# First layer of a four-part network: long products split over slots, and the values' product with the probabilities stationary

## The chip, the core and the metric

The kernel runs on one core of a Trainium2 chip. The metric is the device time of one execution in microseconds (us), the median of several runs. The engines are PE (TensorE: matmuls and transposes, with its weight loads shown as PEld), DVE (VectorE), ACT (ScalarE), POOL (GpSimd) and SP (SyncE, which issues the DMAs). Each takes its instructions in program order and waits on semaphores.

## What is computed

x is 1024 rows (two sequences of 512) by 1024 columns, float32. Four layers follow each other; the change touches the first alone, a state-space block around an attention of 16 heads of 16 and a gated product with the context. Cut to what matters:

```python
y = jnp.einsum('blhc,hoc->bloh', x, W)                  # rat_read: 3 outputs of 256 (attention), 2 (mlp)
yn = (y - mu) * jax.lax.rsqrt(var + EPS)                # then gamma, beta
scores = jnp.einsum('bqhd,bkhd->bhqk', q, k) / np.sqrt(HD)
p = jax.nn.softmax(jnp.where(mask, scores, -1e30), axis=-1)
o = jnp.einsum('bhqk,bkhd->bqhd', p, v)
o_d = y @ wod_w.T                                       # rat_write: 256 outputs, 8 of a low rank
delta = jax.nn.softplus(delta_low @ du_w.T + du_b)
A_bar = jnp.exp(delta * A_neg)
h = hs * A_full + out * B_full                          # the new hidden state
mlp_out = jax.nn.silu(gate) * up                        # gate, up: 1024 wide, from the context
x = x + jnp.tanh(g) * layer(layernorm(x))
```

`rat_read`, attention and `rat_write` come first, then `rat_read`, gate, up and a second `rat_write`. The later layers are a mixture of experts, a cross attention and an fp8 feed-forward; they are not changed.

## The kernel before

The 1024 rows are eight tiles of 128 rows; tiles 0 to 3 are the first sequence, 4 to 7 the second. Each tile has an attention side (s = 0) and an mlp side (s = 1). Attention runs one head of one tile per *slot*: 128 slots, tile n has slots 16n to 16n + 15, and tile n sees the keys of the tiles of its sequence up to itself (1 to 4 blocks of 128).

The order of all work is written out by hand. `STAGES` (line 180) lists every other step with its side and its offset: step `(name, s, off, parts)` of tile n is issued in slot 16n + off, on every engine that has a function of that name. In a slot each engine first takes its attention steps and then the steps of `plan(slot)`, older tiles first. For head u, PE computes the scores (`scores`, slot u), turns the probabilities (`turn_probs`, slot u + 3) and multiplies with the values (`pv`, u + 4). DVE masks and takes the minimum (`mask_min`, slot u) and makes the low part of the turned probabilities (`low_probs`, u + 3). ACT makes the exponentials (`probs`, u + 1) and the high part (`high`, u + 3). Products with the probabilities are made in two float32r parts each, high and low.

`pv` (line 626) keeps V stationary, 16 or 32 columns (value and low part side by side), and moves 128 columns of probabilities, so its result comes out with the head's dimensions on partitions. ACT copies two heads at a time (`outputs`, line 463), and PE turns them back and adds the low part with a matmul against two stacked identities (`turn_back`, line 649), into the second half of bank 4. At a tile's end DVE divides by the sums (`finish`, line 852) into `att`, two slots after the last head's product.

All other products go round through three shared PSUM banks (5, 6, 7) in the order of the program: `writes` makes PE wait until the bank's last reader is done, `reads` makes the reader wait for the product. The steps that the change touches: `qkv` (queries, keys and values; PE line 577, DVE line 796), `y` (line 557), `gu0` and `gu1` (`gate_up`, line 697: for half 0 or 1 of 1024 columns first the gate, then the up product, both in one slot), with SiLU on ACT (line 514) and the product on DVE (`gated`, line 932) in the same slot; `od` on the mlp side (line 674: eight products of 376 columns in one slot), with ACT's copy and DVE's `ab` (line 863) in that slot; `state` (line 918: four operations of 128x768 on DVE).

A full float32 matmul is two instructions on PE, a transpose and a float32r matmul one. ACT loads a table (line 377) when a step needs a function that the loaded one lacks: SiLU, and Tanh for the decays, lie in other tables than the exponentials of the heads.

Of the kernel before, what the change touches and what calls it, by code (L numbers as in the profile page):

```python
# [60 lines left out]
def build(nc, a, out):  # L61
    ctx = ExitStack()
    with ctx:
# [24 lines left out]
        def end_stage():  # L88
# [47 lines left out]
        OT0 = [r0.take(f"OT{j}", [2 * HD0, 2, P], F32) for j in range(2)]  # L136
# [17 lines left out]
        att = Region(r0.at).take("att", [P, H], F32)  # L154
# [20 lines left out]
        back0 = r0.take("back0", [2 * HD0, HD0], F32)  # L175
# [4 lines left out]
        STAGES = [("stats", 0, -27, 1), ("rstd", 0, -26, 1), ("norm", 0, -25, 1), ("hT", 0, -24, 2), ("y", 0, -22, 2),  # L180
                  ("yst", 0, -21, 1), ("yrs", 0, -20, 1), ("yn", 0, -19, 1), ("ynT", 0, -18, 2), ("qkv", 0, -12, 2),
# [6 lines left out]
                  ("u", 1, 50, 1), ("decay", 1, 50, 1), ("A", 1, 51, 1), ("state", 1, 52, 1), ("newx", 1, 53, 1),  # L188
                  ("xst", 1, 54, 1)]
# [4 lines left out]
        def plan(slot):  # L194
            for n in range(NT):
                for name, s, off, nparts in STAGES:
                    if NH0 * n + off == slot:
                        for part in range(nparts):
                            yield name, s, n, part
# [4 lines left out]
        READERS = {"hT": 1, "y": 1, "ynT": 1, "qkv": 1, "qT": 1, "kT": 1, "yT": 1, "od": 2, "dl": 1, "z": 1, "gu0": 1, "gu1": 1,  # L204
# [2007 lines left out]
```

## Time and profile before

| quantity | value |
|---|---|
| median of 3 runs | 2815.05 us (2813.09 to 2815.21) |
| profiled execution | 2813.82 us |
| its span, first to last instruction | 2812.1 us |
| mean granted clock of TensorE over the span | 0.871 |
| first layer | up to 692.0 us of the span |

The page gives the busy time of each engine, the waits and the costliest groups of instructions. The granted clock is the share of TensorE's full clock that a stretch had. A wait is idle time of an engine, put down to what ended it. In the first layer the slots differ in length, since every sixteenth slot has the same steps beside its head, and the stretches below are cut at the first scores of tiles.

### The profile page before, as it was taken

Reading aid. Unit: us, or ns where it says so; the run is one execution under the profiler, and the core shown is the slowest. Engines: PE = TensorE matmul, PEld = TensorE weight load, DVE = VectorE, ACT = ScalarE, POOL = GpSimd, SP = SyncE. Lnnn points to the kernel's source line nnn. Section 1 sums busy time; section 2 is a strip of 40 time slices with the busy share of each in tenths; the row PEclk is TensorE's granted clock in tenths of the full one; section 3 lists DMA queues with packets and bytes.
Section 4 is the critical chain, followed back from the end, with each engine's and each line's share of the span. In section 5 each row is a group of like instructions: output and inputs, shape, how many; then the busy total and the mean of one; then the engine's idle time right before and its main releaser. Section 6 shows DMA issues by size and latency. Waiting matters only on the chain. (4 is left out here: it accounts for less than half of the span.)

```text
span 2812.1 us, 37019 instructions
## 1 busy us (share of the span) xinstructions
PE 2352.6 (84%) x12950; PEld 1864.8 (66%) x12950; DVE 2092.6 (74%) x3498; ACT 1633.1 (58%) x3463; POOL 557.7 (20%) x405
## 2 busy tenths in 40 slices
PE   5888788864399991899998999982689989889898
PEld 4655565642177771788886888871567768668686
DVE  3556555555288876899997999979877797886975
ACT  3566565652177771798887889974534344343432
POOL 1111111122200003011010010005443433433331
PEclk7588767776699995899998999995799999999999
DMA  8000000000555634000000000001000000000003
GB/s 302 1 1 1 1 1 1 1 1 2 202 211 186 221 116 168 8 1 2 1 1 12 1 1 1 1 32 40 27 19 19 19 16 19 20 19 19 16 12 120
DMA packets 33803, 129.62 MB, mean 46 GB/s; under 512 B 5354, under 2 KB 7427, under 8 KB 28948
## 3 DMA queue, kind: packets, MB, share of 16 engines
q1 hardware_dynamic: 29012, 110.48, 11.2%
q0 software_dynamic: 4608, 16.78, 1.5%
q8 instruction: 105, 1.72, 0.3%
q14 instruction: 78, 0.64, 0.1%
HBM read 161.33 MB, written 40.89 MB: 72 GB/s over the span
## 5 line engine op out<-in xcount | busy, mean ns | idle before, releaser
L1723 DVE CUSTOM_DVE_ANT_0 a_probs<-psum,mask 128x1024 f32<-128x1024 f32 x256 | 310.3, 1213 | 53.2 <-PE psum L1612 53.2
L1732 DVE TENSOR_TENSOR a_PT_lo<-psum,a_PT_hi 128x512 fp32r<-128x512 f32 x512 | 328.4, 682 | 14.4 <-ACT a_PT_hi L1529 14.4
L1529 ACT ACTIVATE a_PT_hi<-psum 128x512 fp32r<-128x512 f32 x512 | 276.6, 593 | 70.3 <-PE psum L1624 70.0
L1519 ACT ACTIVATE a_probs<-a_probs,a_smin 128x1024 f32<-128x1024 f32 x256 | 294.9, 1152 | 13.0 <-DVE a_smin L1723 13.0
L1624 PE MATMUL psum<-ident,a_probs 128*128 128x128 f32 x2048 | 276.4, 278 | 10.3 <-DVE a_PT_lo L1732 10.0
L1641 PE MATMUL psum<-a_PT_hi,a_V 128*64 128x256 f32 x1024 | 277.6, 299 | 1.4 <-DVE a_PT_lo L1732 1.4
L1624 PEld LDWEIGHTS psum<-ident,a_probs 128*128 128x128 f32 x2048 | 234.7, 142 | 57.3 <-issue 24.8
L1387 DVE TENSOR_TENSOR We_lo<-We_raw,We_hi 128x2048 fp32r<-128x2048 f32 x92 | 209.5, 2291 | 62.0 <-ACT We_hi L1223 61.9
L1887 POOL TENSOR_TENSOR f_v<-f_v,f_round 128x1024 f32<-128x1024 f32 x64 | 154.2, 2409 | 467.3 <-DVE f_v L2084 467.3
L1641 PE MATMUL psum<-a_PT_lo,a_V 128*32 128x256 f32 x1024 | 236.0, 279 | 0.0
L2037 PE MATMUL psum<-f_W1T_hi,f_DT_hi 128*128 128x512 f32 x448 | 187.8, 419 | 50.6 <-DVE f_W1T_lo L2051 50.6
L1223 ACT ACTIVATE We_hi<-We_raw 128x2048 fp32r<-128x2048 f32 x92 | 175.9, 1918 | 80.6 <-PE psum L1291 53.0
L1612 PE MATMUL psum<-a_kT,a_qT 128*128 128x512 f32 x512 | 179.0, 433 | 3.4 <-DVE a_qT L1712 1.3
L2006 PE MATMUL psum<-f_W0T_hi,f_XT_hi 128*128 128x512 f32 x448 | 180.3, 402 | 1.8 <-DVE f_W0T_lo L2051 1.8
L2037 PE MATMUL psum<-f_W1T_lo,f_DT_hi 128*128 128x512 f32 x448 | 180.7, 403 | 0.0
L2037 PE MATMUL psum<-f_W1T_hi,f_DT_lo 128*128 128x512 f32 x448 | 180.5, 403 | 0.0
L2006 PE MATMUL psum<-f_W0T_lo,f_XT_hi 128*128 128x512 f32 x448 | 175.1, 391 | 0.0
L2006 PE MATMUL psum<-f_W0T_hi,f_XT_lo 128*128 128x512 f32 x448 | 175.0, 391 | 0.0
L1927 ACT ACTIVATE f_v<-f_raw,f_inv 128x128 f32<-128x128 bf16 x512 | 156.3, 395 | 18.6 <-DVE f_inv L2081 18.6
L1990 PE MATMUL psum<-ident,f_v 128*128 128x128 f32 x512 | 79.5, 305 | 91.1 <-POOL f_v L1889 84.5
L1289 PE MATMUL psum<-We_hi,e_HT_hi 128*128 128x512 f32 x368 | 148.6, 404 | 0.0
L1959 ACT ACTIVATE f_DT_hi<-psum 128x512 fp32r<-128x512 f32 x56 | 33.5, 597 | 197.1 <-PE psum L2016 197.1
(292 smaller groups left out, 5545.4 us busy)
## 6 DMA issues: line engine op xcount, KB each, us to landing
We_raw<-in_we SPq DMA_DIRECT2D x92, 1024.0 KB
f_raw<-in_w SPq DMA_DIRECT2D x56, 256.0 KB, 2.6
e_hs<-e_slots SPq DMA_DIRECT2D x23, 512.0 KB, 3.4
e_results<-e_y SPq DMA_DIRECT2D x23, 512.0 KB, 2.7
X<-in_x SPq DMA_DIRECT2D x8, 512.0 KB, 7.4
out_x<-X SPq DMA_DIRECT2D x1, 4096.0 KB, 11.9
f_x<-out_x SPq DMA_DIRECT2D x8, 512.0 KB, 8.5
out_x<-f_x SPq DMA_DIRECT2D x8, 512.0 KB, 2.7
```

Source lines behind the costliest of these rows:

```text
L1223: act.activation(Wh[(j * NU + u) % RING][:], raw[:, 2 * u:2 * u + 2, :], ACT.Copy).then_inc(s_whi, 1)
L1387: dve.tensor_tensor(Wl[g % RING][:], raw[:, 2 * u:2 * u + 2, :], Wh[g % RING][:].bitcast(F32), ALU.subtract).then_inc(s_wlo, 1)
L1519: act.activation(Pb[:, w % NPB, :], Pb[:, w % NPB, :], ACT.Exp, scale=-1.0, bias=smin[:, n % 2, h:h + 1], accum_out=rsum[:, n % 2, h:h + 1 ...
L1529: act.activation(PTh[j][:, 4 * half:4 * half + 4, h % 2, :], bank[4 + half].rearrange("p (c q) -> p c q", q=P), ACT.Copy).then_inc(done, 1)
L1612: ins = pe.matmul(bank[2 * (u % 2) + half], qT[n % 2][:, h, :], kT[:, h // REP, 512 * half:512 * half + 512], start=True, stop=True)
L1624: ins = pe.transpose(bank[4 + half][:, c * P:c * P + P], Pb[:, w % NPB, cols], k.ident[:])
L1641: ins = pe.matmul(dst, vals, pt[q % 2][:, c].rearrange("p e q -> p (e q)"), start=c == 0 and pt is PTh, stop=last and pt is PTh)
L1723: dve.tensor_tensor_reduce(Pb[:, w % NPB, :], sc, mask[:, n % TB], -1.0, 3e38, ALU.add, ALU.min, smin[:, n % 2, h:h + 1]).then_inc(s_m, 1)
L1732: dve.tensor_tensor(PTl[j][:, c, h % 2, :], bank[4 + half].rearrange("p (c q) -> p c q", q=P), PTh[j][:, c, h % 2, :].bitcast(F32), ALU.su ...
L1927: ins = act.activation(v[i % 2][:, c, :], raw[i % 2][:, c, :], ACT.Copy, scale=inv[:, i % 2, c:c + 1])
L2006: pe.matmul(bank[t % 4], x[:, t, kc, :], w[:, kc, :], start=i == 0, stop=False)
L2037: ins = pe.matmul(o, DT[t % 2][x][:, c, :], W1[w][:, c, cols], start=i == 0 and f > 0, stop=i == len(steps) - 1)
```

## The change

Five things change, all in the first layer.

1. `pv` makes the turned probabilities stationary (128 columns) and moves V (32 or 16 columns). Rows of x are then the result's partitions, each head has 32 columns of bank 4, and `outputs`, `turn_back` and the tile `OT` go. `finish` copies the high parts, adds the low parts and multiplies by the inverse sums, one slot earlier; the next tile's first head waits until the adding is done (`s_os`).
2. `gu0` and `gu1` become `gate` and `up`, each in two halves, one half a slot; SiLU takes both halves in one step. `od` of the mlp side is cut into `oda` and `od`, four products each, in two slots. The two parts of `y` on the attention side and the two of `qkv` lie in two slots each.
3. On DVE `qkv` becomes `rope` and `vlo`, `state` becomes `state1` and `state2`, `ab` and `pos` (formerly `od` and `z`) stand a slot behind the products that they read.
4. All offsets are set anew. The attention side's preparation begins at -21 instead of -27, and the mlp side lies 3 to 7 slots later (`hT` 33 to 36, `xst` 54 to 61).
5. `att` moves onto the memory of `inT1`, with waits to match.

```diff
--- before.py
+++ after.py
+        att_at = r0.at + 2 * 3 * P * 4
         inT = [r0.take(f"inT{s}", [P, 2 * (3 - s), P], F32) for s in range(2)]
+
+        att = Region(att_at).take("att", [P, H], F32)
...
-        OT0 = [r0.take(f"OT{j}", [2 * HD0, 2, P], F32) for j in range(2)]
...
-        STAGES = [("stats", 0, -27, 1), ("rstd", 0, -26, 1), ("norm", 0, -25, 1), ("hT", 0, -24, 2), ("y", 0, -22, 2),
...
-                  ("xst", 1, 54, 1)]
...
+        STAGES = [("stats", 0, -21, 1), ("rstd", 0, -20, 1), ("norm", 0, -19, 1), ("hT", 0, -18, 2),
+                  ("y", 0, -15, (0,)), ("y", 0, -14, (1,)), ("yst", 0, -13, 1), ("yrs", 0, -12, 1), ("yn", 0, -11, 1),
+                  ("ynT", 0, -9, 2), ("qkv", 0, -8, (0,)), ("qkv", 0, -7, (1,)), ("rope", 0, -7, 1), ("vlo", 0, -6, 1),
+                  ("hi", 0, -6, 1), ("lo", 0, -5, 1), ("lo2", 0, -4, 1), ("qT", 0, -3, 2), ("kT", 0, -2, 2),
+                  ("yT", 0, 24, 1), ("od", 0, 25, 1), ("ab", 0, 26, 1), ("dl", 0, 26, 1), ("z", 0, 27, 1), ("pos", 0, 28, 1),
+                  ("e1", 0, 29, 1), ("soft", 0, 30, 1), ("u", 0, 31, 1), ("decay", 0, 31, 1), ("A", 0, 32, 1),
+                  ("state1", 0, 33, 1), ("state2", 0, 34, 1),
+                  ("hT", 1, 36, 2), ("y", 1, 37, 1), ("yst", 1, 38, 1), ("yrs", 1, 39, 1), ("yn", 1, 40, 1), ("ynT", 1, 41, 1),
+                  ("gate", 1, 42, (0,)), ("gate", 1, 43, (1,)), ("silu", 1, 43, 1), ("up", 1, 44, (0,)), ("up", 1, 45, (1,)),
+                  ("y2T", 1, 46, 2), ("oda", 1, 47, 1), ("od", 1, 48, 1), ("ab", 1, 49, 1), ("dl", 1, 49, 1), ("z", 1, 50, 1),
+                  ("pos", 1, 51, 1), ("e1", 1, 52, 1), ("soft", 1, 53, 1), ("u", 1, 54, 1), ("decay", 1, 54, 1), ("A", 1, 55, 1),
+                  ("state1", 1, 56, 1), ("state2", 1, 58, 1), ("newx", 1, 60, 1), ("xst", 1, 61, 1)]
...
-            def silu(half):
-                def does_(s, n, part):
-                    if part:
-                        return
-                    need("silu_and_others")
-                    src, done = reads(act, ("gu0", "gu1")[half], 1, n, 0)
...
+            def silu(s, n, part):
+                need("silu_and_others")
+                if n:
+                    act.wait_ge(s_hn, order[1, n - 1] + 1)
+                for half in range(2):
+                    src, done = reads(act, "gate", 1, n, half)
                     act.activation(y2[:, 512 * half:512 * half + 512], src[:], ACT.Silu).then_inc(done, 1)
...
                 if h == 0:
                     copied(pe, "qkv", 0, n, 1)
+                    if n:
+                        pe.wait_ge(s_os, n)
                 pe.wait_ge(s_pts, u + 1)
-                if h == 1 and n:
-                    pe.wait_ge(s_ya, n)
-                if u % 2 == 0 and u:
-                    pe.wait_ge(s_ot, u // 2)
-                o = bank[4]
-                cols = slice(u % 2 * P, u % 2 * P + P)
+
+                o = bank[4][:, 2 * HD0 * h:2 * HD0 * (h + 1)]
...
-                        ins = pe.matmul(dst, vals, pt[:, u % 2, c * P:c * P + P], start=c == 0 and pt is (PT if t else PTl),
+                        ins = pe.matmul(dst, pt[:, u % 2, c * P:c * P + P], vals, start=c == 0 and pt is (PT if t else PTl),
                                         stop=last and pt is PT)
                 ins.then_inc(s_pv, 1)
-
-            def turn_back(g):
...
+                    bk = uses["od", 1, n, 0][0]
+                    dst, done = bank[bk], s_full[bk]
+                    for kc in range(4, KD):
+                        ins = pe.matmul(dst[:, 0:NW], hT1[:, kc, :], wwT[1][:, kc, :], start=False, stop=kc == KD - 1)
                 ins.then_inc(done, 1)
+
+            def oda(s, n, part):
+                all_copied(pe, "y2T", 1, n)
+                dst, _ = writes(pe, "od", 1, n, 0)
+                for kc in range(4):
+                    pe.matmul(dst[:, 0:NW], hT1[:, kc, :], wwT[1][:, kc, :], start=kc == 0, stop=False)
...
-                dve.wait_ge(s_ob, NH0 // 2 * (n + 1))
-                dve.wait_ge(s_ri, n + 1)
+                dve.wait_ge(s_pv, NH0 * (n + 1))
+                if n >= 2:
+                    product_done(dve, "up", 1, n - 2, 1)
                 if n:
                     product_done(dve, "yT", 0, n - 1)
...
+                o = bank[4].rearrange("p (h s d) -> p h s d", s=2, d=HD0)
+                v = att[:].rearrange("p (h d) -> p h d", d=HD0)
+                dve.tensor_copy(v, o[:, :, 0, :]).then_inc(s_oh, 1)
+                dve.wait_ge(s_oh, n + 1)
+                dve.tensor_tensor(v, v, o[:, :, 1, :], ALU.add).then_inc(s_os, 1)
+                dve.wait_ge(s_os, n + 1)
+                dve.wait_ge(s_ri, n + 1)
+                dve.tensor_tensor(v, v, bc(rinv[:, n % TB], 2, HD0), ALU.mult).then_inc(s_ya, 1)
...
-            def state(s, n, part):
+            def state1(s, n, part):
                 i = order[s, n] + 1
...
+
+            def state2(s, n, part):
+                i = order[s, n] + 1
+                h = hid[:, n % HR].rearrange("p (i c) -> p i c", c=C)[:, :, 0:C - 1]
                 dve.wait_ge(s_w1, i)
...
-                if 0 <= slot - 6 < U and (slot - 6) % NH0 == NH0 - 1:
-                    finish((slot - 6) // NH0)
+                if 0 <= slot - 5 < U and (slot - 5) % NH0 == NH0 - 1:
+                    finish((slot - 5) // NH0)
```

The order on PE around the second sequence's first tile, in the stretch with the first gate half. Before (`ctxT,inT` is gate and up, `ident,att` is `yT`, `ident,hid` is `hT`, `V0s` with `PT` is `pv`, `back` is `turn_back`):

```order
L645 MATMUL psum<-PT_hi,V0s 32x128
L703 MATMUL psum<-ctxT,inT_73 128x512 x4
L662 MATMUL psum<-ident,att 128x128 x2
L554 MATMUL psum<-ident,hid 128x128 x8
L613 MATMUL psum<-kT,qT 128x128
L623 MATMUL psum<-ident,Pb 128x128
L654 MATMUL psum<-back_133,OT_84 128x16 x2
L645 MATMUL psum<-PT_lo,V0s 32x128
L645 MATMUL psum<-PT_hi,V0s 32x128
L684 MATMUL psum<-wwT_117,attT 128x376 x2
```

The same place now:

```order
L637 MATMUL psum<-V0s,PT_lo 128x32
L637 MATMUL psum<-V0s,PT_hi 128x32
L694 MATMUL psum<-ctxT,inT_73 128x512 x2
L681 MATMUL psum<-ident,od_88 8x128
L606 MATMUL psum<-kT,qT 128x128
L616 MATMUL psum<-ident,Pb 128x128
L637 MATMUL psum<-V0s,PT_lo 128x32
L637 MATMUL psum<-V0s,PT_hi 128x32
L694 MATMUL psum<-ctxT,inT_73 128x512 x2
L686 MATMUL psum<-duT_119,dlT_90 128x256
```

Between two heads there stood four products of 512 columns, then transposes that wait for the shared banks; now there are two at a time with a head between, the values' product has 128x32 for 32x128, and `turn_back` is gone.

DVE in the slot of the mlp side's state, before (`ubuf`, `hid` are the state, `qk`, `yn` and `V0s` are `qkv`, `rinv` opens `finish`):

```order
L922 SCALAR_TENSOR_TENSOR ubuf<-abar,ubuf 128x768
L925 TENSOR_TENSOR hid<-hid,abar 128x256x3
L927 TENSOR_TENSOR ubuf<-ubuf,thb 128x768
L930 TENSOR_TENSOR hid<-hid,ubuf 128x256x3
L781 BN_STATS yst_65<-yn_63 128x6 x2
L785 BN_AGGR ymv_67<-yst_65 128x2 x2
L809 TENSOR_TENSOR qk<-psum,cosb 128x512
L813 TENSOR_TENSOR yn_62<-psum,nsinb 128x32x8
L814 TENSOR_TENSOR yn_62<-psum,sinb 128x32x8
L816 TENSOR_TENSOR qk<-qk,yn_62 128x512
L801 TENSOR_TENSOR V0s<-psum,V0s 128x16x16
L854 RECIPROCAL rinv<-rsum 128x16
```

Now, around the same rotation:

```order
L796 TENSOR_TENSOR qk<-psum,cosb 128x512
L800 TENSOR_TENSOR yn_62<-psum,nsinb 128x32x8
L801 TENSOR_TENSOR yn_62<-psum,sinb 128x32x8
L803 TENSOR_TENSOR qk<-qk,yn_62 128x512
L830 ISA Pb,smin<-psum,causal 128x128
L830 ISA smin 128x1
L836 TENSOR_TENSOR PT_lo<-psum,PT_hi 128x128
L924 TENSOR_TENSOR ubuf<-ubuf,thb 128x768
L927 TENSOR_TENSOR hid<-hid,ubuf 128x256x3
L864 TENSOR_TENSOR od_88<-psum,wab_117 128x112
L786 TENSOR_TENSOR V0s<-psum,V0s 128x16x16
```

The state's four operations, the rotation and the values' low part stood in one slot between two heads. Now the rotation has a slot, the state's second half shares one with `ab` and the values' low part, and its first half stands two slots ahead of that, outside the rows shown. On ACT the order has 63 table loads before and 51 now.

## Rows read from the trace of the kernel before

**Rows 1.** The page's first line.
```profile
span 2812.1 us, 37019 instructions
```
**Rows 2.** Line 1302, the next layer's first normalisation; duration min/median/max, first and last start.
```profile
L1302 DVE TENSOR_SCALAR e_h<-X,meanvar,rstd x8: 802/804/812, 692.0 to 709.4; 128x1024 f32<-128x1024 f32 x8
```
**Rows 3.** Stretches: length, busy PE, PEld, DVE, ACT, POOL (count), granted clock, DMA.
```profile
48.00:84.00 36.00, 32.13 (x130) 24.91 (x130) 15.52 (x65) 20.50 (x69) 3.19 (x6) 0.55 0.41 132
...
131.00:202.00 71.00, 60.73 (x323) 41.13 (x322) 39.77 (x104) 45.71 (x102) 8.14 (x12) 0.84 0.00 1
...
577.00:690.00 113.00, 58.38 (x209) 36.77 (x207) 56.37 (x112) 43.26 (x71) 26.56 (x27) 0.67 0.00 1
...
84.00:577.00 493.00, 418.45 (x2070) 292.54 (x2069) 285.54 (x747) 296.05 (x676) 73.46 (x90) 0.75 0.00 1
```
**Rows 4.** Waits of PE, 84 to 577 us: total us, times, longest.
```profile
PE psum L574 <- DVE yn L793: 22.1, 8, 3.9
PE psum L645 <- DVE att L859: 16.3, 7, 4.0
PE psum L554 <- DVE hid L930: 15.1, 6, 3.6
PE psum L645 <- ACT OT L467: 13.0, 17, 2.0
```
**Rows 5.** Waits of DVE, the same stretch.
```profile
DVE y L939 <- PE psum L703: 47.0, 12, 6.4
DVE od L871 <- ACT od L488: 44.0, 13, 5.2
```
**Rows 6.** Timeline of PE from 316 us: start, us, what, count.
```profile
316.94 6.39 PE L703 MATMUL psum<-ctxT,inT 128*128 128x512 f32 x8
...
325.35 0.61 PE L654 MATMUL psum<-back,OT 32*128 32x16 f32 x4
325.90 0.25 PE L645 MATMUL psum<-PT_lo,V0s 128*32 128x128 f32 x1
```
**Rows 7.** 84 to 577 us, lines 645 (`pv`) and 654 (`turn_back`) alone.
```profile
84.00:577.00 493.00, 71.64 (x584) 50.46 (x584) 0.75 0.00 1
...
84.00:577.00 493.00, 43.97 (x224) 38.30 (x224) 0.75 0.00 1
```
**Rows 8.** Timeline of PE: `pv` at the full clock, `turn_back` and `pv` at the half.
```profile
168.33 0.22 PE L645 MATMUL psum<-PT_hi,V0s 128*32 128x128 f32 x1
...
168.69 2.36 PE L703 MATMUL psum<-ctxT,inT 128*128 128x512 f32 x5
...
370.02 1.03 PE L654 MATMUL psum<-back,OT 32*128 32x16 f32 x4
370.98 0.32 PE L645 MATMUL psum<-PT_lo,V0s 128*32 128x128 f32 x1
371.09 0.31 PE L645 MATMUL psum<-PT_hi,V0s 128*32 128x128 f32 x1
371.20 3.62 PE L566 MATMUL psum<-wblk,hT 128*128 128x64 f32 x16
```
**Rows 9.** Timeline of PE: turning the stacked queries, at the full and the half clock.
```profile
173.28 0.51 PE L595 MATMUL psum<-identr,qs 128*128 128x128 f32 x4 [0.53 <-DVE y L939]
173.62 1.54 PE L566 MATMUL psum<-wblk,hT 128*128 128x96 f32 x12
...
67.57 1.20 PE L595 MATMUL psum<-identr,qs 128*128 128x128 f32 x8
68.56 1.77 PE L566 MATMUL psum<-wblk,hT 128*128 128x96 f32 x7
```
**Rows 10.** Groups: ACT's table loads from 84 to 577 us; line 859.
```profile
L377 ACT ACT_TABLE_LOAD x47 | 60.3, 1283 | 0.8
...
L859 DVE TENSOR_TENSOR att<-psum,rinv x8: 423/425/425, 97.5 to 598.5; 128x256 f32<-128x256 f32 x8
```
**Rows 11.** Timeline: the first tile's keys copied on DVE, and its first scores.
```profile
40.58 1.29 DVE L832 CAST kT<-psum 128x512 fp32r<-128x512 f32 x2 [5.96 <-PE psum L595]
...
47.18 0.47 PE L613 MATMUL psum<-kT,qT 64*128 64x128 f32 x2
```

More of the change, by code:

```diff
@@ L197, in plan @@
                     if NH0 * n + off == slot:
-                        for part in range(nparts):
+                        for part in range(nparts) if isinstance(nparts, int) else nparts:
                             yield name, s, n, part
-        READERS = {"hT": 1, "y": 1, "ynT": 1, "qkv": 1, "qT": 1, "kT": 1, "yT": 1, "od": 2, "dl": 1, "z": 1, "gu0": 1, "gu1": 1,
+        READERS = {"hT": 1, "y": 1, "ynT": 1, "qkv": 1, "qT": 1, "kT": 1, "yT": 1, "od": 2, "dl": 1, "z": 1, "gate": 1, "up": 1,
                    "y2T": 1}
@@ L209, in build @@
             for name, s, n, part in plan(slot):
-                if name not in READERS:
+                if name not in READERS and name != "oda" or (name, s) == ("od", 1):
                     continue
+                name = "od" if name == "oda" else name
                 bk = SHARED[turns % len(SHARED)]
@@ L461, in high @@
                 act.activation(PT[:, u % 2, 0:nk], bank[2 + u % 2][:, 0:nk], ACT.Copy).then_inc(s_ph, 1)
-            def outputs(g):
-                act.wait_ge(s_pv, 2 * g + 2)
-                if g >= 2:
-                    act.wait_ge(s_ob, g - 1)
-                act.activation(OT0[g % 2][:].rearrange("p h q -> p (h q)"), bank[4][0:2 * HD0, 0:2 * P], ACT.Copy
-                               ).then_inc(s_ot, 1)
             def yT(s, n, part):
@@ L534, in _ @@
                     probs(slot - 1)
-                if slot == -18:
+                if slot == -14:
                     angles()
@@ L695, in z, with gate_up, does_ @@
                 pe.matmul(dst[:, 0:H], dlT[s][:], duT[s][:], start=True, stop=True).then_inc(done, 1)
-            def gate_up(name, half):
-                def does_(s, n, part):
-                    if half == 0 and part == 0:
+            def gate_up(name, j):
+                def does_(s, n, half):
+                    if j == 0 and half == 0:
                         all_copied(pe, "ynT", 1, n)
-                    dst, done = writes(pe, name, 1, n, part)
+                    dst, done = writes(pe, name, 1, n, half)
                     for ic in range(2):
-                        ins = pe.matmul(dst[:], inT[1][:, 2 * part + ic, :], ctxT[:, part, ic, 512 * half:512 * half + 512],
+                        ins = pe.matmul(dst[:], inT[1][:, 2 * j + ic, :], ctxT[:, j, ic, 512 * half:512 * half + 512],
                                         start=ic == 0, stop=ic == 1)
@@ L714, in _ @@
                     turn_probs(slot - 3)
-                u = slot - 6
-                if 0 <= u < U and u % 2 == 1:
-                    turn_back(u // 2)
                 if 0 <= slot - 4 < U:
@@ L760, in angles @@
                 const(dve.tensor_scalar(turn[:], turn[:], np.pi / 2, None, ALU.add))
-                assert count == 14
+                assert count == 13
             def stats_(s, n, part):
@@ L794, in yn_, with vlo @@
                 ins.then_inc(sm[s]["yn"], 1)
-            def qkv(s, n, part):
-                half = HD0 // 2
-                if part == 1:
+            def vlo(s, n, part):
                     bk, _, before, _ = uses["qkv", 0, n, 1]
@@ L802, in qkv, with rope @@
                                       V0s[:, n % KR, :, 0, :].bitcast(F32), ALU.subtract).then_inc(s_read[bk], 1)
-                    return
+            def rope(s, n, part):
+                half = HD0 // 2
                 if n == 0:
@@ L930, in state, with up @@
                 dve.tensor_tensor(h, h, ubuf[:].rearrange("p hs (r c) -> p (hs r) c", c=C - 1), ALU.add).then_inc(s_hn, 1)
-            def gated(name, half):
-                def does_(s, n, part):
-                    if part == 0:
-                        return
-                    copied(dve, name, 1, n, 0)
-                    src, done = reads(dve, name, 1, n, 1)
-                    v = y2[:, 512 * half:512 * half + 512]
-                    dve.tensor_tensor(v, src[:], v, ALU.mult).then_inc(done, 1)
-                return does_
+            def up(s, n, half):
+                copied(dve, "gate", 1, n, half)
+                src, done = reads(dve, "up", 1, n, half)
+                v = y2[:, 512 * half:512 * half + 512]
+                dve.tensor_tensor(v, src[:], v, ALU.mult).then_inc(done, 1)
             def newx(s, n, part):
```

64 lines of the change are left out of this document (22 added, 42 removed), and 6 rows, old and new, of the table STAGES.

## The prediction

> **What bounds the kernel now.** I began with the page: 2812.1 us of span [rows 1]. The profiled execution took 2813.82 us, 1.7 us more than its span; the median of the three runs is 2815.05, which is 1.2 us above it. The sum below is made against the profiled execution, and the result is moved by that 1.2 us. The runs lie within 2.1 us of each other (0.08%), so about 0.2%, 5.6 us, is the least that a measurement can tell from no change.
>
> The change touches the first layer alone. Its end is where the next layer's first normalisation starts, 692.0 us [rows 2]; all that follows is the same code on the same data and is taken as unchanged.
>
> Next I read the first layer by stages [rows 3]. From 84 to 577 us lie the 112 heads of tiles 1 to 7, the stretch where attention and the dense products run together: 493 us, of which TensorE (PE) is busy for 418.5, VectorE (DVE) for 285.5 and ScalarE (ACT) for 296.1. PE is the bound, at 85%, and neither of the others is above 61%. The granted clock there is 0.75 on the mean, that is, half of the time at each of its two levels (1.2 and 2.4 GHz). What PE does not use, 74.5 us, is the second quantity. The waits of PE in that stretch [rows 4] name it: 22.1 us before the turn of the normalised y, 16.3 before the values' product until `att` is written, 15.1 before the turn of the hidden state, 13.0 before the values' product until the outputs' copy. The first and third have one shape: the producer stands one slot ahead of PE's turn, DVE is late in that slot, and PE, which takes its instructions in order, stands still with every score and product behind it.
>
> Why is DVE late? It waits in turn for PE and ACT within one slot [rows 5]: 47.0 us in 12 waits for the gate and up products, 44.0 us in 13 waits for the copy behind the product `od`. Both follow long blocks on PE that stand in a single slot, such as the eight instructions of 512 columns that run from 316.94 for 6.39 us [rows 6].
>
> **The change part by part.**
>
> *Turning back is gone.* In the stretch `turn_back` is 224 matmul instructions, 43.97 us of PE busy time [rows 7]. The pair for two heads takes 0.55 us at the full clock (325.35 to the next start at 325.90 [rows 6]) and 0.96 at the half (370.02 to 370.98 [rows 8]); 56 pairs at the mean of the two, 0.755 us, are 42 us, in agreement. PE is the bound, so it counts whole: **-44 us**. ACT's copy of the outputs goes too, and with it PE's wait for it: **-13 us**.
>
> *The values' product, turned round.* There are 584 of these instructions in the stretch, before and after, 71.64 us of PE [rows 7]. Until now the stationary side was 16 or 32 columns of V and 128 columns moved: six take 0.36 us at the full clock (168.33 to 168.69), 60 ns each, and two take 0.22 at the half (370.98 to 371.20), 110 ns each [rows 8]. Now 128 columns of probabilities are stationary and 16 or 32 move, a form that the trace doesn't have for these numbers. The nearest row is the turn of the stacked queries, of the same type with 128 stationary columns: four in 0.34 us at the full clock (173.28 to 173.62), 85 ns, and eight in 0.99 at the half (67.57 to 68.56), 124 ns [rows 9]. I take that price, since loads of 128 columns follow each other there too: +25 and +14 ns, on the mean 19.5, times 584 is **+11 us**. The upper end is the price of `turn_back`, 128 stationary columns of full float32 and 16 moving: 137 and 240 ns each, +104 ns on the mean, +60 us. The lower end is a price that follows the moving columns: 71.6 times 24/128 is 13.4, so -58 us.
>
> *Long products split, and consumers moved away from producers.* `yn` of the attention side now stands two slots ahead of its turn instead of one, the last half of the state two slots ahead of `hT`; `state` itself is cut in two. So the 22.1 and 15.1 us should go: **-37 us**. New waits come in. By the rotation of the three shared banks, `z` now takes the bank of the first gate half and stands still until SiLU has read it, and in the slot of `y2T`, `kT` and `hT` two more wait for copies of that slot. Three places in each of seven tiles, at some 1 us (the one such wait to be seen now is 0.53 us [rows 9], but ahead of SiLU stand a table load of 1.28 us [rows 10] and two attention steps of ACT): **+20 us**, an estimate.
>
> *`finish`.* Three dependent DVE operations in place of one of 425 ns [rows 10]. PE's first head of the next tile waits until the second is done, where now the second head waits for the only one. The 16.3 us stay, and one more operation in seven tiles adds **+3 us**. The third hides in the four slots until `yT`.
>
> *Edits at nothing.* SiLU for both halves in one place saves 12 table loads (63 rows in ACT's order, now 51), 12 times 1.28 us of ACT, which is busy for 60% of the stretch: PE covers it. If PE ceased to be the bound, these 15 us would count as a gain. DMAs, SP and POOL keep their instructions; POOL's order changes with the slots, and with 73.5 busy us in 493 [rows 3] it has room for that.
>
> *The ends.* Before the first score PE waits until the second tile's y is turned: the first scores start at 47.18 although the keys are copied at 41.87 [rows 11]. These turns move into tile 0's heads, which saves 5 us and costs 4 there: **-1 us**. At the other end the mlp side of each tile lies 3 to 7 slots later, so the tail of one more tile (state, new x, its statistics) falls behind the last score, into a stretch where DVE is busy for 56.4 of 113 us [rows 3]. Half of DVE's time there is free, so most of it hides: **+6 us**, an estimate.
>
> Sum: -44 - 13 + 11 - 37 + 20 + 3 - 1 + 6 = -55. From 2813.8 that is 2758.8; by the median, **2760 us**.
>
> **The rivals.**
>
> *A, the values' product gets cheap.* If the moving columns set its price, the term is -58 and not +11: 2760 - 69 = 2691 us. For it: 128 stationary columns of this type cost 85 ns where float32 costs 137 [rows 6, 9], so the price of 128 columns is not fixed. Against it: `turn_back` with its 16 moving columns costs more than twice what today's product costs with 128, so there the stationary side sets the price. The Trainium skill (TensorE: Matmul & The Clock Gate, section on weight-path perf modes) has a fast weight load for 128 weights that are not float32, in four parallel chunks; that this is what makes 85 of 137 no run here shows. Chance 0.14.
>
> *B, slower: the clock falls.* The granted clock is 0.55 from 48 to 84 us, where the heads run with no gate, up or mlp product, and 0.84 from 131 to 202, where those long blocks have begun [rows 3]. The eight from 316.94 run in 6.39 us, and behind them the pair of `turn_back` takes 0.55 us [rows 6], where it took 0.96 at the half [rows 8]: the block ended at the full clock. Cut in two with a head between, such blocks may no longer raise it. The Trainium skill (the same page, section Loop structure matters more than you think) says this of any kernel: products back to back keep the clock, waits between them lose it; by that rule the split speaks against itself, and the trace agrees as far as the two stretches go. Price: PE's work after the change is 418.5 - 44 + 11 = 385.5 us at 0.75, its waits 16.3 + 3 + 20 and some 5 of small ones, 44. At a mean clock c the stretch takes 289/c + 44, which reaches today's 493 at c = 0.64. Below that the kernel is slower; at 0.60 it is 526, +33, with the ends +38: 2853 us. Against it: the blocks keep their columns, and one half of a block at the low clock still holds PE for some 3.2 us. Chance 0.11.
>
> *C, the waits only move.* ACT gets the mlp side's decays and the attention side's scaled turns in one slot, DVE has work of other stages in six slots running. If PE then waits for them as it does now, the -37 and -13 come back: 2810 us. For it: DVE and ACT wait for PE because they follow it in order, and that stays. Against it: they are idle for 40% of the stretch, and nearly every pair is now a slot apart. Chance 0.15, half of it within 0.2%.
>
> **How the numbers follow.** The forecast, 2725 to 2800, has 0.60. Faster by over 0.2%: 0.60 + 0.14 + 0.07 of C = 0.81; within 0.2%: 0.08; slower: 0.11, nearly all of it B. The range runs from A with the cheap product, 2691, to C, 2810, where the dearest product (+60 in place of +11) also ends, 2809. B and the tails beyond, under 0.2, lie outside.
>
> **What would show it.** The next layer's first normalisation starts near 637 us instead of 692. No `turn_back`; 584 values' products in the stretch of tiles 1 to 7 with 80 to 85 us of PE (about 13 if A holds, above 110 at the upper end). PE's waits for `yn` and the hidden state under 10 us together, the wait at the first head still near 19. Granted clock about 0.75 over that stretch; at 0.64 or less B has come. If PE's waits stay at 70 us, C has. The forecast is wrong if the first layer ends after 685 or before 600.

## The result and the profile after

The changed kernel takes 2794.14 us (median of four runs, 2792.80 to 2795.13), the kernel before 2815.13 beside it: a ratio of 0.9925, 95% interval 0.9908 to 0.9943. It is 21 us faster, where 55 were forecast; the time lies 34 us above the forecast and inside the range.

The page's first line of the changed kernel, its stretches (length, then busy PE, PEld, DVE, ACT, POOL, granted clock, DMA share and GB/s), and the same for the values' product alone, which is line 637 now:

```profile
span 2793.4 us, 36329 instructions
```
```profile
39.00:72.70 33.70, 30.98 (x111) 24.04 (x112) 16.18 (x67) 17.60 (x60) 2.66 (x6) 0.50 0.70 234
...
555.80:672.00 116.20, 66.36 (x216) 41.20 (x215) 55.92 (x116) 44.04 (x72) 27.10 (x28) 0.70 0.00 1
72.70:555.80 483.10, 433.27 (x1849) 322.32 (x1849) 289.34 (x769) 265.10 (x612) 66.63 (x90) 0.70 0.00 1
...
72.70:555.80 483.10, 114.08 (x584) 108.60 (x584) 0.70 0.00 1
```

Set beside [rows 3] and [rows 7]: the stretch of tiles 1 to 7 took 493 us and takes 483.1. Its start moved from 84 to 72.7. PE did less waiting there, 49.8 us in place of 74.5, but more work, 433.3 in place of 418.5, although `turn_back` with its 44.0 us is gone. The product alone went from 71.6 us to 114.1. The granted clock sank from 0.75 to 0.70. The next layer's first normalisation, in the timeline of DVE, comes at 673.83 instead of 692.0 [rows 2], so the first layer explains 18.2 of the 18.7 us by which the span is shorter:

```profile
673.83 1.54 DVE L1295 TENSOR_SCALAR e_h<-X,meanvar,rstd 128x1024 f32<-128x1024 f32 x2 [5.65 <-POOL rstd L1006]
```

By stage these 18.2 us are 11.3 before tile 1's scores, 9.9 in the stretch, and 3.0 given back behind it (118.0 us from the stretch's end to that normalisation, 115 before).

The waits of PE in the stretch (total us, times, longest), where [rows 4] had `yn`, `att`, the hidden state and the outputs' copy:

```profile
PE psum L681 <- DVE od L864: 20.8, 11, 3.3
PE psum L637 <- issue: 11.8, 7, 2.7
PE psum L686 <- ACT y L519: 5.9, 5, 1.5
PE psum L547 <- DVE kT L819: 5.4, 5, 1.5
PE psum L578 <- ACT inT L426: 4.4, 3, 2.3
```

All four waits of before are gone. The second row is the first head of a tile, seven times; the profile names no releaser ("issue"), but each of these waits ends 0.1 us after the adding in `finish` (line 851), for which the code waits there. The largest is new: `dl` (line 681) stands in the slot of `ab` (line 864), and PE waits there for DVE. And DVE, in its own waits, hardly waits for gate and up (7.7 us, 47.0 in [rows 5]) and more for the scores (110.4 us, 50.7 before):

```profile
DVE Pb L830 <- PE psum L606: 110.4, 67, 4.3
...
DVE y L933 <- PE psum L694: 7.7, 7, 2.9
```

PE is now more clearly the bound, and its work got dearer. Two places of PE's timeline show the price of the product, at the half clock and at the full one (start, duration; the start-to-start distance counts, since ends overlap):

```profile
299.83 0.37 PE L637 MATMUL psum<-V0s,PT_lo 128*128 128x32 f32 x1
300.04 0.38 PE L637 MATMUL psum<-V0s,PT_hi 128*128 128x32 f32 x1
...
311.20 0.27 PE L637 MATMUL psum<-V0s,PT_lo 128*128 128x32 f32 x1
311.32 0.26 PE L637 MATMUL psum<-V0s,PT_hi 128*128 128x32 f32 x1
```

0.21 us and 0.12 us. Over all neighbours in the first layer, more than 200 pairs at each clock, the median is 112 ns at the full clock and 214 at the half, where the kernel before has 60 and 107. That is the distance of two neighbouring `turn_back` instructions before, 112 and 214.

### The profile page after: what moved, and what is told of

It reads as the page before. It is cut to its first block and busy times, and to the rows that moved or that the text cites. A ratio compares the mean times of both kernels' runs of the same rounds, so it can differ in the third digit from the quotient of the medians.

```text
span 2793.4 us, 36329 instructions
## 1 busy us (share of the span) xinstructions
PE 2370.4 (85%) x12694; PEld 1893.9 (68%) x12694; DVE 2094.9 (75%) x3513; ACT 1596.9 (57%) x3387; POOL 549.2 (20%) x405
## 5 line engine op out<-in xcount | busy, mean ns | idle before, releaser
L1522 ACT ACTIVATE a_PT_hi<-psum 128x512 fp32r<-128x512 f32 x512 | 276.3, 592 | 70.4 <-PE psum L1617 69.9
L830 DVE CUSTOM_DVE_ANT_0 Pb<-psum,causal 128x128 f32<-128x128 f32 (+3 forms) x128 | 62.2, 487 | 124.5 <-PE psum L606 123.6
```

Source lines behind the costliest of these rows:

```text
L1522: act.activation(PTh[j][:, 4 * half:4 * half + 4, h % 2, :], bank[4 + half].rearrange("p (c q) -> p c q", q=P), ACT.Copy).then_inc(done, 1)
```

## The experiments

All twelve, with the stretch of tiles 1 to 7 cut at the same places of the program in each. "Other work" is PE's busy time without the values' product and `turn_back`; a dash was not taken out.

| kernel | median us | ratio to before (95%) | stretch | PE busy | PE idle | product | other work | clock |
|---|---|---|---|---|---|---|---|---|
| before | 2815.13 | | 493.0 | 418.5 | 74.5 | 71.6 | 302.8 | 0.75 |
| the change | 2794.14 | 0.9925 (0.9908 to 0.9943) | 483.1 | 433.3 | 49.8 | 114.1 | 319.2 | 0.70 |
| e1 turned product alone | 2829.06 | 1.0035 (1.002 to 1.005) | 508.3 | 439.4 | 68.9 | 117.6 | 321.8 | 0.69 |
| e1b the same, own memory | 2825.98 | 1.0038 (1.0027 to 1.0049) | 505.0 | 436.0 | 69.0 | 116.6 | 319.4 | 0.69 |
| e2 slots alone | 2768.49 | 0.9812 (0.9781 to 0.9843) | 462.5 | 417.0 | 45.5 | 71.6 | 302.3 | 0.76 |
| e3 before, wide load | 2874.45 | one run | 550.4 | 499.5 | 50.9 | 128.1 | 324.5 | 0.69 |
| e4 change, wide move | 2780.91 | 0.9857 (0.9827 to 0.9887) | 469.9 | 415.8 | 54.1 | 116.1 | 299.6 | 0.74 |
| e7 four heads turned at once | 2741.59 | 0.9719 (0.9689 to 0.9749) | 439.1 | 366.1 | 73.0 | 69.0 | 286.6 | 0.81 |
| e8 and copied earlier | 2738.21 | 0.9717 (0.9694 to 0.9741) | 435.2 | 362.6 | 72.6 | 70.8 | - | 0.81 |
| e9 and `dl` a slot later | 2712.12 | 0.9625 (0.9599 to 0.9651) | 407.3 | 354.9 | 52.4 | 69.9 | - | 0.83 |
| e10 change, `dl` a slot later | 2767.59 | 0.9798 (0.9777 to 0.9819) | 459.2 | 413.1 | 46.1 | 109.3 | 303.7 | 0.73 |
| e11 slots, nothing split | 2815.38 | 0.9979 (0.9962 to 0.9997) | 500.7 | 424.1 | 76.6 | - | - | 0.76 |
| e12 slots, gate and up whole | 2792.09 | 0.9924 (0.9906 to 0.9941) | 473.4 | 410.4 | 63.0 | - | - | 0.78 |
| e13 slots, y and qkv whole | 2782.53 | 0.9878 (0.9861 to 0.9894) | 476.7 | 413.0 | 63.7 | - | - | 0.78 |

The experiments ran on several chips, with the kernel before beside each group; its median there lay between 2814.95 and 2823.92 us. The ratios are taken within a group. A difference of two medians from different groups can be off by some microseconds, and a stretch is that of one profiled execution.

### One half of the change at a time

The turned product on the slots of before (e1, e1b):

```diff
-                        ins = pe.matmul(dst, vals, pt[:, u % 2, c * P:c * P + P], start=c == 0 and pt is (PT if t else PTl),
+                        ins = pe.matmul(dst, pt[:, u % 2, c * P:c * P + P], vals, start=c == 0 and pt is (PT if t else PTl),
...
-                    turn_back(u // 2)
...
-                    outputs(u // 2)
...
-                    finish((slot - 6) // NH0)
+                    finish((slot - 5) // NH0)
```

> The table of slots of before, with the values' product turned as in the change (the turned probabilities stationary, no copy of outputs, no turn_back, the three-step finish). T (theory now: the turned product costs 112 ns an instruction at full clock and 213 at half, so in the stretch of tiles 1 to 7 it gives back 42 of the 44 us that turn_back's leaving frees): 2800 to 2815 us, the stretch 483 to 493 us, the product's PE time there 105 to 115 us at a granted clock of 0.72 to 0.76. R1 (the recorded sum: product 80 to 85 us, turn_back and the wait for the output's copy gone): about 2767 us, the stretch near 447. R2 (the product is dear only because the split slots leave short stretches of PE work at half clock): the product's pitch near 85 ns on average and the clock 0.75, 2775 us.

> As the first kernel with the turned product on the slots of before (2829 us), but the attention's result has memory of its own: there it lay over the inputs of the second products, which another tile overwrites, so the first layer's result was not the reference's. T (instructions and waits are the same, only the place differs): 2820 to 2832 us, the clock of the stretch 0.68 to 0.71, the product 112 to 120 us. R (the shared place had made waits of its own): 2800 to 2815 us.

In e1 the first layer's result is not the reference's, since `att` lies over inputs that another tile overwrites; e1b gives it memory of its own. The two agree within 0.03% by their ratios, less than their intervals, so no price of the shared memory is to be seen. By itself the turned product makes the kernel slower, by 0.38%. e1's T had the price of the product nearly right (117.6 us, 105 to 115 expected), but the total and the stretch too low and the clock too high; e1b's T held. Its stretch, and the wait of PE that grew most:

```profile
82.10:587.10 505.00, 436.00 (x1843) 326.04 (x1843) 290.10 (x762) 282.23 (x622) 73.60 (x90) 0.69 0.00 1
```
```profile
PE psum L632 <- DVE PT_lo L823: 20.9, 18, 2.2
```

In the stretch of e1b the product is up by 45.0 us (116.6 less 71.6) and `turn_back` down by 44.0; PE idles 5.5 us less, since the waits for the copy and for `att` went, and those for the low part of the probabilities (3.2 to 20.9) and for the hidden state (15.1 to 22.5) rose; but PE's other work, the same instructions, takes 319.4 us in place of 302.8, at a granted clock of 0.69 in place of 0.75.

The slots of the change with the product, `outputs` and `turn_back` of before (e2; the lines are those above, the other way round):

```diff
+                u = slot - 6
+                if 0 <= u < U and u % 2 == 1:
+                    turn_back(u // 2)
                 if 0 <= slot - 4 < U:
                     pv(slot - 4)
```

> The table of slots, the split products and the earlier first tiles of the change, with the values' product of before (values stationary, outputs copied by ScalarE, turned back by turn_back). T (the slots bring what the change brings, the product nothing): 2792 to 2803 us; first score near 39 us (47.2 before), waits of PE for yn and the hidden state under 5 us together, and a new wait of dl for ab of about 20 us. R1 (recorded sum: waits of 37 us gone, 20 new, 6 at the start): 2792 as well, but with e1 then at 2767. R2 (the slots lower the granted clock and so cost what they win): 2810 to 2820 us, the clock of the stretch 0.70 where before has 0.75.

Every theory was too pessimistic: 2768.5 us, 47 below before and 26 below the change. Its stretch and PE's waits:

```profile
73.10:535.60 462.50, 416.96 (x2073) 294.49 (x2073) 284.58 (x755) 278.76 (x668) 68.40 (x90) 0.76 0.00 1
```
```profile
PE psum L703 <- DVE od L886: 18.6, 11, 2.8
PE psum L650 <- ACT OT L475: 14.3, 15, 2.7
PE psum L650 <- DVE att L874: 4.3, 7, 0.6
PE psum L559 <- DVE kT L845: 4.1, 5, 1.1
PE psum L708 <- ACT y L528: 3.7, 5, 0.9
```

PE's work is that of before, at the clock of before. The 30.5 us by which the stretch is shorter are idle time: 22.1 and 15.1 for `yn` and the hidden state are gone and the wait for `att` fell from 16.3 to 4.3, while `dl` and two smaller ones came in. Another 11 us come ahead of the stretch, as in the change. So the gain of the change is the gain of its slots, less what its product costs on them: 26 us by the medians, 16.3 of it PE's work in the stretch (42.5 for the product and 16.9 for the other work against 43.1 for `turn_back`) and 4.3 idle time.

### Which part of the slots

```diff
-("gate", 1, 42, (0,)), ("gate", 1, 43, (1,)), ("silu", 1, 43, 1), ("up", 1, 44, (0,)), ("up", 1, 45, (1,)),
+("gate", 1, 42, 2), ("silu", 1, 43, 1), ("up", 1, 44, 2),
...
-("oda", 1, 47, 1), ("od", 1, 48, 1)
+("oda", 1, 48, 1), ("od", 1, 48, 1)
...
-("y", 0, -15, (0,)), ("y", 0, -14, (1,))
+("y", 0, -15, 2)
...
-("qkv", 0, -8, (0,)), ("qkv", 0, -7, (1,))
+("qkv", 0, -8, 2)
```

All of it is e11, the first piece alone e12, the last two e13.

> The kernel with the slots of the change and the product of before (2768.5 us), but no long product split over slots: both parts of y and of the query, key and value projection in one slot, both halves of gate in slot 42, both of up in 44, and all eight rows of the second od in slot 48. T (what pays is that the stages stand further from what they wait for; the split itself adds little): 2765 to 2778 us. R (the split pays): 2782 to 2800 us, PE's waits at scores, y products or the first head larger by 10 us or more, or the clock of the stretch at 0.72 or less where the split has 0.76.

> The kernel with the slots of the change and the product of before (2768.5 us), with only gate and up back in one slot each (both halves of gate in slot 42, both of up in 44), the other products split. All blocks whole gave 2815.4 us, so the splits are worth 47 us there. T (gate and up are the longest blocks, 3.4 us in a slot at the full clock, and carry most of it): 2790 to 2806 us. R (od, or y and the projection, carry it): 2766 to 2778 us.

> The same kernel (2768.5 us) with only y and the query, key and value projection back in one slot each, gate, up and od split. T (they carry little): 2768 to 2782 us. R (they carry more than half): 2792 us or more. If this and the kernel with gate and up whole together stay more than 15 us short of the 47, the second od's split carries the rest, or the splits only pay together.

In e11 it is R, and by more than its range: without the splits nearly the whole gain of e2 is gone, 47 us by the medians and by the ratios. T held in e12; e13 is half a microsecond above T's range and far from R's. How the 47 divide stays open. By the medians gate and up carry 24 us, y and the projection 14, and 9 are left for od's split or for the splits together. By the ratios they carry 32 and 19, and nothing is left. In the profiled stretches it is 11 and 14 of 38. The waits of PE in e11 show how the splits work:

```profile
PE psum L650 <- ACT OT L475: 19.9, 16, 3.5
PE psum L708 <- ACT y L528: 14.8, 6, 2.6
PE psum L703 <- DVE od L886: 13.7, 6, 2.8
PE psum L716 <- DVE V0s L812: 13.4, 5, 3.4
```

`z` (line 708) waits until SiLU has read its bank, 14.8 us against 3.7 in e2, and the gate product (line 716) until DVE has read the values' bank, 13.4 against nothing. In all PE idles 31 us more than in e2; another 7 us of the stretch are PE work. The three shared banks go round in the order of the program; two parts in one slot bring the next user to the bank before its reader had a turn. In e12 the first of these waits is back (14.8), in e13 the second (13.5). The clock says nothing against the splits: 0.76 whole, 0.76 split.

### What sets the product's price

Before, with 128 stationary columns in place of 16 or 32 (e3), and the change, with 128 moving columns in place of 16 or 32 (e4; the last three heads move 96, 64 and 32):

```diff
-                    V = V0s[:, (n - t + c) % KR, h]
-                    steps = [(o[0:2 * HD0, cols], V.rearrange("p s d -> p (s d)"), PT), (o[0:HD0, cols], V[:, 0, :], PTl)]
+                    V = V0s[:, (n - t + c) % KR, min(h, NH0 - 4):min(h, NH0 - 4) + 4].rearrange("p h s d -> p (h s d)")
+                    steps = [(o[:, cols], V, PT), (o[:, cols], V, PTl)]
```
```diff
-                o = bank[4][:, 2 * HD0 * h:2 * HD0 * (h + 1)]
+                top = min(h + 4, NH0)
+                o = bank[4][:, 2 * HD0 * h:2 * HD0 * top]
...
-                    steps = [(o, both, PT), (o[:, 0:HD0], V[:, 0, :], PTl)]
+                    both = V0s[:, (n - t + c) % KR, h:top].rearrange("p h s d -> p (h s d)")
+                    steps = [(o, both, PT), (o, both, PTl)]
```

> Before, with 128 columns of values loaded as the stationary side of every product of values (the head's 32 and those of the three heads after it) where before loads 32; the moving side stays 128 columns of the turned probabilities. Heads 13 to 15 of the first layer get wrong values, and the rows of the result that are not copied are left out. T (the load of 128 columns sets the price): start to start 112 ns at full clock and 213 at half, in place of 60 and 107, so 35 to 45 us more in the stretch and 2845 to 2860 us. R (a short moving side of 32 columns sets it): 60 and 107 as before, 2815 us.

> The change, with 128 columns of values moved in every product of values (the head's 32 and those of the three heads after it, whose places are written again later) where the change moves 32. T (the load of 128 stationary columns sets the price, the move hides under it): start to start stays 112 ns at full clock and 213 at half. For the clock two outcomes: T1 (the sunk clock comes from the few columns moved in the long product): the clock of the stretch goes back from 0.70 to 0.74 or more, and 2765 to 2780 us although more is computed; T2 (it does not): 0.69 to 0.71 and 2790 to 2797 us. R (load and move add up): 152 and 293 ns on average, 30 to 40 us more PE work, 2825 us or more.

In PE's timeline of e3 the starts are 0.11 us apart at the full clock and 0.21 at the half, with 128 columns moving as in the kernel before:

```profile
304.21 0.27 PE L645 MATMUL psum<-PT_lo,V0s 128*128 128x128 f32 x1
304.32 0.27 PE L645 MATMUL psum<-PT_hi,V0s 128*128 128x128 f32 x1
...
312.93 0.41 PE L645 MATMUL psum<-PT_hi,V0s 128*128 128x128 f32 x1
313.14 0.41 PE L645 MATMUL psum<-PT_lo,V0s 128*128 128x128 f32 x1
```

And in e4, with 128 columns moving for most heads, the distance is still 112 and 214 ns. So in this product 128 stationary columns set the price, and up to 128 moving columns add nothing to it. e3's total is 14 us above what T gave: the product takes 56 us more, not 35 to 45, and the other work, which T left alone, takes 324.5 us at a clock of 0.69.

e4 is T1's outcome, 1 us beyond its upper bound: computing more made the kernel 13 us faster. Its stretch, and the product alone:

```profile
71.80:541.70 469.90, 415.76 (x1848) 309.57 (x1848) 289.57 (x768) 265.33 (x612) 67.55 (x90) 0.74 0.00 1
...
71.80:541.70 469.90, 116.12 (x584) 104.40 (x584) 0.74 0.00 1
```

The product costs about what it cost in the change, the clock is back at 0.74, and the other work takes 299.6 us in place of 319.2. So the sunk clock comes with the turned product, beside its own price: e1b and the change lose 0.06 with it on either set of slots, e3 loses as much with wide loads, and moving more columns under the same loads gives most of it back. The product is not all that the clock depends on, as the next runs show.

### The new wait, and better kernels

The chain from `dl` to `state1` one slot later, in the change (e10); the mlp side likewise:

```diff
-("ab", 0, 26, 1), ("dl", 0, 26, 1), ("z", 0, 27, 1), ("pos", 0, 28, 1),
+("ab", 0, 26, 1), ("dl", 0, 27, 1), ("z", 0, 28, 1), ("pos", 0, 29, 1),
```

> The change itself, with the chain from dl to state1 one slot later in both halves (dl stands there in the slot of ab, the addition that it waits for: 20.8 us of PE's waits in tiles 1 to 7, 11 times). T (that wait is a price of the new table of slots that the sum left out): the wait falls under 4 us and the change's 2794 us to 2765 to 2780. R (PE's waits move on to the next step of the chain, or the clock, already at 0.70, sinks further and takes it back): 2784 to 2796 us.

It is T by the total: 26.6 us off the change by the medians, 36 by the ratios. The 20.8 us wait is gone. But PE's idle time fell only from 49.8 to 46.1 us, for other waits came in its place, as R had it:

```profile
72.60:531.80 459.20, 413.07 (x1845) 308.07 (x1845) 283.97 (x762) 262.55 (x611) 69.66 (x90) 0.73 0.00 1
```
```profile
PE psum L637 <- issue: 15.4, 6, 3.6
PE psum L588 <- DVE spab L877: 8.2, 5, 1.7
PE psum L578 <- DVE yn L801: 6.9, 4, 1.8
```

Of the 23.9 us by which the stretch is shorter, 20.2 are PE work: the clock rose from 0.70 to 0.73, where R had it sink, and the other work fell from 319.2 to 303.7 us. Why the clock rose is not shown.

Then the other way round the price: keep the 32-column loads and make `turn_back` cheap (e7). ACT's copies put four heads on 128 partitions, and one product with a 128x64 matrix of stacked identities turns the four:

```diff
+                for e in range(2):
+                    at = 2 * HD0 * (2 * g % 4 + e)
+                    ins = act.activation(OT0[g // 2 % 2][at:at + 2 * HD0, :], bank[4][0:2 * HD0, e * P:e * P + P], ACT.Copy)
...
+                pe.matmul(bank[4][:, 2 * P + 4 * HD0 * q:2 * P + 4 * HD0 * (q + 1)], OT0[g % 2][:],
+                          back0[:].rearrange("p h d -> p (h d)"), start=True, stop=True).then_inc(s_ob, 1)
```

> The slots of the change, with the values stationary as before (60 ns full, 107 half) and the results of four heads stacked on 128 partitions by the copies of ScalarE (two of 32x128 a pair in place of one of 32x256), then turned back by one product of four heads in place of four of one: 28 turn_back instructions in tiles 1 to 7 in place of 112. T: against the change the product of the stretch falls from 114 to about 72 us and turn_back costs some 5 to 8 us, so 35 us less PE work; if each microsecond of PE work counts in full, 2758 us, and 2770 if the ScalarE copies (56 more in the stretch) or the wait for them bring 12 back. R (PE work is not what sets the length of the slots, ScalarE and VectorE do): within 5 us of e2 and of the change, 2790 to 2798 us.

Its stretch:

```profile
72.90:512.00 439.10, 366.13 (x1907) 252.85 (x1908) 283.31 (x755) 291.58 (x724) 68.09 (x90) 0.81 0.00 1
```

The time is 16 us below T's: `turn_back` in the stretch falls to 10.54 us, and with the clock at 0.81 the other work falls too, to 286.6 us. PE works 67 us less than in the change and idles 23 more; 30.3 us of its idle time are waits for ACT's copies, 14.3 in e2. e8 takes the copies forward, e9 adds the edit of e10:

```diff
-                u = slot - 5
-                if 0 <= u < U and u % 2 == 1:
-                    outputs(u // 2)
...
+                u = slot - 4
+                if 0 <= u < U and u % 2 == 1:
+                    outputs(u // 2)
```

> The kernel with four heads turned back at once (2741.6 us), with ScalarE copying a pair's outputs in the slot of the pair's second product, ahead of the stages, where it stood first in the next slot. There PE waited 30.3 us in the stretch for these copies (27 times). T: the wait falls to under 10 us, 2715 to 2728 us. R (ScalarE then waits for PE's product in the slot and is late with its other work: queries, hidden state, SiLU): 2738 to 2750 us.

> As the kernel with the early copies, and the chain from dl to state1 one slot later in both halves, so that dl no longer stands in the slot of the addition ab that it waits for (20.5 us in the stretch, 11 times). T: that wait goes, under 4 us, and 12 to 20 us come off the kernel with the early copies. R (the wait moves on to z, to the next projection, or to the hidden state, whose slack of one slot is used up): within 5 us of it.

e8 is a miss for T, and R's outcome: the wait for the copies fell to 3.4 us as meant, but the idle time stayed (73.0 and 72.6 us). PE's waits in e8 show where it went:

```profile
PE psum L702 <- DVE od L886: 22.2, 11, 3.3
PE psum L592 <- ACT inT L428: 11.9, 6, 3.4
PE psum L707 <- ACT y L530: 11.5, 6, 2.1
PE psum L652 <- DVE PT_lo L862: 9.1, 7, 1.8
```

In e9 the wait of `dl` goes, and this time most of it as idle time (72.6 us to 52.4): 26 us off e8, more than T gave, and at 2712.12 us it beats both kernels, by 3.75% the one before. Its stretch:

```profile
70.70:478.00 407.30, 354.85 (x1904) 250.72 (x1905) 276.22 (x749) 289.68 (x724) 70.35 (x90) 0.83 0.00 1
```

## Why the prediction missed

The stretch was to lose 60 us and lost 9.9. The 50 are three terms: the product 31 (+42.4 us in place of +11), the rest of PE's work 16.4 (319.2 in place of 302.8, for the clock), and the waits 2 (49.8 us idle, where the sum leaves 74.5 - 13 - 37 + 20 + 3 = 47.5).

- **The values' product, the step that failed.** "I take that price, since loads of 128 columns follow each other there too": the row taken was a transpose of float32r [rows 9], and its price is not the product's, though shape and type are the same. In the changed kernel two of these transposes (line 588) still start 85 ns apart at the full clock and 127 at the half, two products 112 and 214. Two transposes of float32, those of the state (line 547), start 110 and 214 apart, so the low price is that of the float32r transpose alone; what makes it no run here shows. The loads of the changed kernel in the stretch (busy us, mean ns), the product and the turn of the stacked keys:

```profile
L637 PEld LDWEIGHTS psum<-V0s,PT_hi 128*128 128x128 f32 x292 | 77.8, 266 | 12.6 <-issue 12.4 <-DVE PT_lo L836 0.2
L637 PEld LDWEIGHTS psum<-V0s,PT_lo 128*128 128x128 f32 x292 | 69.3, 270 | 2.0 <-issue 1.9 <-DVE PT_lo L836 0.2
...
L588 PEld LDWEIGHTS psum<-identr,ks 128*128 128x128 f32 x48 | 5.2, 147 | 0.8 <-issue 0.8
```

  These means mix the two clocks; over the first layer the product's loads last 193 ns at the full clock and these transposes' 141, at the half 334 and 182. The right row was in hand as the upper end: `turn_back`, a product with 128 stationary columns [rows 6, 8]. Its 137 and 240 ns were read to the start of the next product and so came out high; two neighbours stand 112 and 214 apart, which over the two clocks is 80 ns above the old product, some 46 us for 584, against 42.4 measured. The Trainium skill (TensorE: Matmul & The Clock Gate, section LDWEIGHTS) says that a load takes its number of columns over 1.2 in ns, whatever the rows: 107 ns for 128. Taken for the distance of two neighbours, this agrees with the trace at the full clock, 112 ns with 32 rows (`turn_back`) and with 128 (the product); at the half it doesn't, 214 for both.
- **Turning back, -44, and the copy, -13.** The first held, and the product took it back. The wait for the copy is gone as a row, but not as time: in e1b PE's idle time fell by 5.5 us alone, though the wait for `att` went with it.
- **The clock, taken as 0.75.** It fell to 0.70, not to rival B's 0.64, and not for B's reason: the split blocks keep it (e2, 0.76, and e11 with whole blocks, 0.76), the turned product lowers it (e1b, 0.69). The rule on loop structure that was weighed there (the Trainium skill, the same page, section Loop structure matters more than you think) isn't borne out for this split, by the same two runs.
- **Consumers apart, -37, new waits +20.** The two waits are gone. Of the new ones those named (`z` at SiLU's bank, `hT` at the copy of its slot) are 11.3 us in place of 20. Two were not named: `qkv` behind the copy of its inputs, 4.4, and `dl` behind `ab`, 20.8, whose removal in e10 brought 26.6, most of it through the clock. That the sum of the waits came out is luck in part: the wait at the first head is 11.8 and not 19, and what was left out nearly cancels with what was put too high or fell away besides.
- **The slots, under-rated.** By the sum's terms they alone were worth -37 + 20 - 1 + 6 = -12; e2's first layer ends at 652.8, -39. The start gives 11 where -1 was put down, the wait for `att` 12, and the product took this back. The two errors are of opposite sign, and the change landed in the range by that luck: with the sum's slots, and the product and the clock as measured, the sum gives 2808.
- **Rivals A and C.** A needed a price that follows the moving columns; e4 shows that they cost nothing here. The faster load that the Trainium skill (that page, section Weight-path perf modes) has for 128 weights that are not float32 is not to be seen in this float32r product: its neighbours stand 112 and 214 ns apart, as those of the float32 `turn_back` do. C needed PE's waits to stay at 70 us; they are 49.8.

How the chip decides on the clock stays open. It came out lower with 128 stationary columns (e1b, e3), and higher with more moved columns under the same loads (e4), with `dl` a slot later (e10) and with fewer `turn_back` instructions (e7). What these have in common no run here shows.

## What to carry to other kernels

At the shapes measured here the wide stationary side made the product dear, and the wide moving side did not: so try the narrow operand on the stationary side when the other is 128 wide, and make the turn back cheap by stacking results on all partitions before one product. Price an edit from a row of the same kind of instruction, a product by a product, even if a transpose has the nearer shape and type, and ask of work that is added or removed what it does to the clock of all the rest. Split long products over slots so that each shared bank's reader has a turn before the next writer comes, and put every consumer in a slot behind its producer; one step left beside its producer cost here more than the whole change brought, 26.6 us against 21, though PE's idle time fell by 3.7 us alone.

## What the runs showed of the hardware

- With the same 584 instructions, 128 moving columns for most heads in place of 16 or 32 left the distance at 112 and 214 ns, and the granted clock was 0.74 in place of 0.70, so that more work made the kernel 13 us faster.
- Instructions with 128x128 stationary, start to start at the full and the half clock: float32r products 112 and 214 ns, float32r transposes 85 and 127, float32 transposes of the state 110 and 214, all in the changed kernel.
- The same other work of PE took 324.5 us at a granted clock of 0.69, 302.3 at 0.76 and 286.6 at 0.81: by an estimate from these, a hundredth of the clock is worth some 3 us in this stretch, (324.5 - 286.6) / 12.
